# Zeroing of the sorted rows in sixteen pieces from the first context loop, and tile loops written out

## The chip, the cores and the metric

The kernel runs on one core of a Trainium2 chip. The metric is the device time of one execution in microseconds. Times inside the profile count from the first instruction of the span.

## What is computed

A four-layer transformer block on x of 32 sequences of 64 tokens with 256 features (2048 rows). Each layer adds a gated cross-attention to a context of 32 x 64 x 128, and then a gated mixture of eight experts of which each token uses its best two:

```python
x = x + jnp.tanh(g_xattn[0]) * _L0_xattn_ref(_layernorm(x), ctx_1024, ...)
x = x + jnp.tanh(g_ffn[0])   * _L0_ffn_ref(_layernorm(x), ...)
...
x = x + jnp.tanh(g_xattn[3]) * _L3_xattn_ref(_layernorm(x), ctx_1024, mask, ...)
x = x + jnp.tanh(g_ffn[3])   * _L3_ffn_ref(_layernorm(x), ...)
```

The attentions differ in heads and in what is done to queries and keys: layer 0 normalises 16 narrow heads and has a second set of weights for the last 16 keys, layer 1 has 16 heads of 128 with a root-mean-square norm, layer 2 has 32 heads of 8 with rotary positions, layer 3 has a mask. The experts have hidden sizes 128, 176, 256 and 16. All is in float32.

## The kernel before, in words

The program is written engine by engine: each stage is a block in which SyncE (SP), PE, ScalarE (ACT), GpSimd (POOL) and VectorE (DVE) each have a list of instructions and wait for semaphores. The next block begins when all engines are through with this one. The rows of x stay in SBUF as 16 tiles of 128 rows. The eight stages run in the order l0x, l0f, l1x, l1f, l2x, l2f, l3x, l3f (x for attention, f for experts). The first (l0x) and third (l2x) attention are `narrow_attention`; the second (l1x) is `normed_attention` and the fourth (l3x) `masked_attention`.

**Tile loops.** In the attention stages each engine's work on one tile is a function `tile(i)`, and `over_tiles` (line 51) runs it over the 16 tiles. Tile 0 is written out, the tiles from 1 on are a loop on the engine with its counter in a register, and the last `tail` tiles (1 to 3, by what a tile does for the tiles after it) are written out again. In a loop the semaphore values that are waited for and the addresses of a tile are worked out from the counter by register instructions. The last stage loops over four groups of four tiles in the same way. The three large expert stages have no loops: all their tiles are written out.

```python
    body(0)
    with eng.Fori(1, n - tail) as i:
        body(i)
    for i in range(n - tail, n):
        body(i)
```

**Context loads.** SP's part of each attention is `load_contexts` (line 857): in tile i it loads the context of tile i + 1 (`c_tok`, line 848) once PE has turned tile i, and in tile 0 it then issues the loads of the next stage's weights (`load_next`, through line 142).

**Sorted rows.** The three large expert stages sort the tokens by expert. GpSimd scatters the normalised rows into `expert_rows`, a table in DRAM of 19456 rows; the experts read it in tiles of 128 rows, and rows that no token fills must be numbers. So the table is zeroed once. In the block that prepares the first attention (`run_l0x`, from line 1998), GpSimd makes the head masks, clears 2048 columns of `attn_w` that this stage doesn't use (line 2012), tells ScalarE of it, and goes on with constants for the sorting (`earlier`, `tile_starts`, `tile_ids`, lines 2015 to 2021) and masks for this stage (to line 2026). ScalarE then issues 19 DMAs of 1 MB from the cleared columns into the table (`fill_rows`, line 393). In the same block PE turns six small rows, and VectorE prepares biases (to line 2047). The first expert stage waits on `zero_fill` before it loads the next weights and before it scatters (lines 466 and 662).

Ahead of that, the setup block (from line 251) loads x and the first weights, and GpSimd writes constants.

Of the kernel before, what the change touches and what calls it, by code (L numbers as in the profile page):

```python
# [12 lines left out]
F32 = mybir.dt.float32  # L13
U32 = mybir.dt.uint32
I32 = mybir.dt.int32
U8 = mybir.dt.uint8
ALU = mybir.AluOpType
# [3 lines left out]
P = 128  # L21
# [29 lines left out]
def over_tiles(eng, body, tail=1, n=TILES):  # L51

    body(0)
    with eng.Fori(1, n - tail) as i:
        body(i)
    for i in range(n - tail, n):
        body(i)
# [15 lines left out]
def flamingo_kernel(nc, io, out, parts):  # L73
    ctx = ExitStack()
    with ctx:
# [174 lines left out]

        with nc.Block() as block:
# [15 lines left out]
            @block.gpsimd  # L267
            def _(pool):
                pool.memset(ident[:, :], 0.0).then_inc(setup, 1)
                pool.memset(ones[:, :], 1.0).then_inc(setup, 1)  # L270
                pool.memset(c_even[:, :, :], 0.0).then_inc(setup, 1)
                pool.memset(c_odd[:, :, :], 0.0).then_inc(setup, 1)
                pool.memset(minus_half[:, :], -0.5).then_inc(setup, 1)
                pool.memset(ln_eps[:, :], LN_EPS).then_inc(setup, 1)
                pool.memset(rms_eps[:, :], P * LN_EPS).then_inc(setup, 1)
                pool.memset(head_eps[:, :], 16 * 1e-6).then_inc(setup, 1)
                pool.iota(iota8[:, :], [[1, EXPERTS]], base=0, channel_multiplier=0,
                          allow_small_or_imprecise_dtypes=True).then_inc(setup, 1)
                pool.wait_ge(setup, 9)
                pool.affine_select(out=ident[:, :], in_=ident[:, :], compare_op=ALU.not_equal, fill=1.0, base=0,  # L280
                                   pattern=[[-1, P]], channel_multiplier=1).then_inc(setup, 1)

# [93 lines left out]
        SLOT_CAP = BATCH * SEQ  # L376
        SLOT_TILES = 2 * BATCH * SEQ // P + EXPERTS - 1
        FILL = 2048
        FILL_ROWS = P * FILL // DIM
        SLOT_ROWS = -(-((EXPERTS - 1) * SLOT_CAP + SLOT_TILES * P) // FILL_ROWS) * FILL_ROWS  # L380
        expert_rows = nc.dram_tensor("expert_rows", (SLOT_ROWS, DIM), F32).ap()
        fills = SLOT_ROWS // FILL_ROWS
        zero_fill = ctx.enter_context(nc.semaphore("zero_fill"))
        route_consts = ctx.enter_context(nc.semaphore("route_consts"))
        earlier = sb("earlier", [P, P])
        slots = sb("slots", [P, TILES, 2], U32)
        shares = sb("shares", [P, 2, TILES])
# [12 lines left out]
        def moe_part(layer, key, hid, nw):  # L400
# [62 lines left out]
            with nc.Block() as block:  # L463
                @block.sync
                def _(sp):
                    sp.wait_ge(zero_fill, 16 * fills)
# [163 lines left out]
                def _(pool):  # L630
# [31 lines left out]
                    pool.wait_ge(zero_fill, 16 * fills)  # L662
# [145 lines left out]
        tile_starts = sb("tile_starts", [P, EXPERTS, TILES])  # L808
        tile_ids = sb("tile_ids", [P, SLOT_TILES])

# [446 lines left out]
        def masked_attention(layer, key, m, w2, score_scale):  # L1257
# [20 lines left out]
            with nc.Block() as block:  # L1278
# [127 lines left out]
                def _(pool):  # L1406
# [5 lines left out]
                    over_tiles(pool, tile, tail=2)  # L1412

                @block.vector
                def _(dve):
# [63 lines left out]
                    over_tiles(dve, tile, tail=2)  # L1479
# [56 lines left out]
        def narrow_attention(layer, key, hd, wq, wo, k_weights, v_weights, keys_main):  # L1536
# [50 lines left out]
            with nc.Block() as block:  # L1587
# [5 lines left out]
                def _(pe):  # L1593
# [121 lines left out]
                    over_tiles(pe, tile, tail=3)  # L1715
# [5 lines left out]
                def _(act):  # L1721
# [83 lines left out]
                    over_tiles(act, tile, tail=3)  # L1805
# [3 lines left out]
                def _(pool):  # L1809
# [23 lines left out]
                    over_tiles(pool, tile, tail=3)  # L1833

                @block.vector
                def _(dve):
# [139 lines left out]
                    over_tiles(dve, tile, tail=3)  # L1976
# [25 lines left out]
        def run_l0x():  # L2002
# [4 lines left out]
            with nc.Block() as block:  # L2007
                @block.gpsimd
                def _(pool):
                    step = in_turn(pool, made)  # L2010
                    make_masks(pool, step, hd)
                    step(pool.memset(attn_w[:, 8192:8192 + FILL], 0.0))
                    pool.sem_inc(route_consts, 1)
                    step(pool.memset(o_all[:, 1536:2304], 0.0))
                    step(pool.memset(earlier[:, :], 1.0))
                    step(pool.affine_select(out=earlier[:, :], in_=earlier[:, :], compare_op=ALU.is_ge, fill=0.0, base=-1,
                                            pattern=[[1, P]], channel_multiplier=-1))
                    step(pool.iota(tile_starts[:, :, :], [[SLOT_CAP, EXPERTS], [P, TILES]], base=0, channel_multiplier=0,
                                   allow_small_or_imprecise_dtypes=True))
                    step(pool.iota(tile_ids[:, :], [[1, SLOT_TILES]], base=0, channel_multiplier=0,  # L2020
                                   allow_small_or_imprecise_dtypes=True))
# [86 lines left out]
        def run_l3f():  # L2108
# [43 lines left out]
            with nc.Block() as block:  # L2152
# [57 lines left out]
                def _(dve):  # L2210
# [54 lines left out]
                    over_tiles(dve, group, tail=2, n=GROUPS)  # L2265
# [140 lines left out]
```

## Time and profile before

| | us |
|---|---|
| median of three runs | 2320.58 (2317.28 to 2322.22) |
| the profiled execution | 2319.88 |
| its span, first to last instruction | 2318.1 |

| stretch of the profiled execution | from, us | to, us |
|---|---|---|
| start to first LayerNorm of l0x | 0 | 44.1 |
| loop of l1x, from PE's first back edge to its last | 621.5 | 1035.6 |
| loop of l3x, the same | 1932.9 | 2208.5 |

Times are microseconds. PE is TensorE's matmul, PEld its weight load, DVE VectorE, ACT ScalarE, POOL GpSimd, SP SyncE; a q behind an engine's name means its queue: instructions that wait, branch, do register work or issue DMAs, and leave the engine idle. A row of the timeline has start, duration, engine, line, operation, out<-in by the program's names, how many such instructions are merged into it, and in brackets the idle time of the engine before it and what ended that. L12 is line 12 of the kernel.

### The profile page before, as it was taken

The page shows a single profiled execution, that of the slowest core. Times are in us where ns is not written, and L with a number is a line of the kernel's source. Part 1 is how long each engine was busy: PE and PEld are TensorE (multiplying, and loading weights), DVE is VectorE, ACT ScalarE, POOL GpSimd, SP SyncE. Part 2 cuts the span into 40 slices and gives each one's busy share as a digit, 9 for nine tenths or more (in the row PEclk, how much of TensorE's full clock was granted, in tenths as well). Part 3 has the DMA queues.
Part 4 walks back from the last instruction along what each step waited for, and adds up shares of the span by engine and source line. Part 5 has one row for each costly group of instructions (what it writes and reads, how often), then busy time and mean ns, then how long its engine had stood idle before and what let it go on. Part 6 is the DMA issues. An engine that isn't in the chain of part 4 may idle for free. (4 is left out here: it accounts for less than half of the span.)

```text
span 2318.1 us, 36405 instructions
## 1 busy us (share of the span) xinstructions
PE 1774.2 (77%) x11236; PEld 1281.2 (55%) x11236; DVE 1307.3 (56%) x3027; ACT 655.8 (28%) x1428; POOL 712.0 (31%) x986
## 2 busy tenths in 40 slices
PE   1688875845899999998497177777579459999986
PEld 0355544633566666665375144444446259999975
DVE  0688873434666666665333488888433345555554
ACT  0243330422333433332032133334023112222211
POOL 1565637132333333333701433333620320000000
PEclk9788875877999999998599588889579779999997
DMA  9300013433000000001132410000422210000001
GB/s 344 122 5 3 5 51 114 129 117 102 6 7 7 6 7 5 7 6 28 65 102 94 124 46 3 3 3 2 139 81 89 84 35 9 10 10 8 9 5 37
DMA packets 102715, 117.48 MB, mean 51 GB/s; under 512 B 19680, under 2 KB 92778, under 8 KB 99434
## 3 DMA queue, kind: packets, MB, share of 16 engines
q1 hardware_dynamic: 88182, 70.99, 9.8%
q0 software_dynamic: 9216, 25.18, 3.2%
q10 hardware_dynamic: 5236, 20.32, 2.3%
q8 instruction: 39, 0.64, 0.1%
q14 instruction: 42, 0.34, 0.1%
HBM read 66.51 MB, written 49.94 MB: 50 GB/s over the span
## 5 line engine op out<-in xcount | busy, mean ns | idle before, releaser
L677 POOL DMA_INDIRECT E<-expert_rows,slots x96 | 90.9, 947 | 343.4 <-DMA expert_rows<-o_all 315.1
L1641 PE MATMUL bank_s<-qk_all,o_all 128*64 128x512 f32 x384 | 141.4, 872 | 64.8 <-DVE E L1891 42.7
L549 PE MATMUL bank_p<-ffn_w,E 128*128 x468 | 171.5, 490 | 0.0
L1581 POOL TENSOR_TENSOR qk_all<-o_all,head_mask 128x512 f32<-128x512 f32 (+1 forms) x64 | 111.1, 1756 | 159.1 <-ACT o_all L1745 126.7
L202 POOL TENSOR_TENSOR var<-mv,ln_eps 128x1 f32<-128x1 f32 x64 | 17.5, 273 | 411.7 <-DVE mv L184 411.7
L1155 POOL TENSOR_TENSOR rnorm<-ssq_e,minus_half 128x4 f32<-128x4 f32 x128 | 128.9, 1007 | 10.1
L767 DVE COPY PT<-bank_s 128x128 f32<-128x128 f32 (+2 forms) x117 | 44.3, 379 | 154.9 <-PE bank_s L559 154.9
L1153 POOL TENSOR_TENSOR ssq_e<-ssq,rms_eps 128x4 f32<-128x4 f32 x128 | 26.9, 210 | 332.2 <-DVE ssq L1167 332.2
L1167 DVE TENSOR_REDUCE ssq<-stage 128x4 f32<-128x512 f32 x128 | 87.8, 686 | 70.2 <-ACT stage L1097 64.1
L982 PE MATMUL bank_p<-attn_w,xcT 128*128 128x512 f32 x256 | 124.6, 610 | 0.6 <-ACT xcT L1090 0.6
L1295 PE MATMUL bank_p<-xcT,attn_w 128*128 128x128 f32 x1024 | 123.6, 280 | 1.2 <-ACT xcT L1371 1.2
L1295 PEld LDWEIGHTS bank_p<-xcT,attn_w 128*128 128x128 f32 x1024 | 120.1, 195 | 3.6 <-ACT xcT L1371 1.8
L1174 DVE TENSOR_TENSOR qn<-bank_p,rnorm 128x512 f32<-128x512 f32 x128 | 88.1, 689 | 60.1 <-POOL rnorm L1155 57.9
L1032 PE MATMUL bank_y<-attn_w,o_all 128*128 128x256 f32 x512 | 118.4, 380 | 0.8 <-DVE o_all L1203 0.8
L1032 PEld LDWEIGHTS bank_y<-attn_w,o_all 128*128 128x128 f32 x512 | 97.2, 190 | 33.6 <-issue 21.5
L1346 PE MATMUL bank_y<-attn_w,o_all 128*128 128x256 f32 x512 | 113.1, 379 | 0.0
L1097 ACT ACTIVATE stage<-bank_p 128x512 f32<-128x512 f32 x128 | 76.3, 596 | 115.5 <-PE bank_p L982 104.4
L993 PE MATMUL bank_t<-ident,qn 128*128 128x128 f32 x512 | 83.0, 285 | 32.8 <-DVE qn L1174 31.8
L1759 ACT ACTIVATE E<-E 128x512 f32<-128x512 f32 x96 | 60.5, 630 | 167.9 <-DVE E L1891 167.9
L1346 PEld LDWEIGHTS bank_y<-attn_w,o_all 128*128 128x128 f32 x512 | 97.3, 190 | 13.2
L658 POOL DMA_INDIRECT expert_rows<-qk_all,slots x96 | 96.0, 1000 | 27.4 <-issue 27.0
L1641 PEld LDWEIGHTS bank_s<-qk_all,o_all 128*64 128x64 f32 x384 | 30.4, 178 | 132.6 <-DVE E L1891 63.0
(314 smaller groups left out, 4071.2 us busy)
## 6 DMA issues: line engine op xcount, KB each, us to landing
expert_rows<-attn_w ACTq DMA_DIRECT2D x19, 1024.0 KB, 16.8
E<-expert_rows SPq DMA_DIRECT2D x117, 128.0 KB, 2.0
expert_rows<-o_all SPq DMA_DIRECT2D x117, 128.0 KB, 1.7
c_tok<-in_ctx_dram SPq DMA_DIRECT2D x64, 64.0 KB, 1.8
attn_w<-in_L_xattn_Wq_dram SPq DMA_DIRECT2D x2, 2048.0 KB, 7.7
attn_w<-in_L_xattn_Wo_dram SPq DMA_DIRECT2D x2, 2048.0 KB, 16.4
ffn_w<-in_L_ffn_wi_dram SPq DMA_DIRECT2D x4, 512.0 KB, 14.7
c_even<-in_ctx_dram SPq DMA_DIRECT2D x32, 64.0 KB, 2.3
```

What stands on the lines that cost most here:

```text
L549: mm = pe.matmul(bank_p[j % 2][:, 0:2 * hid], x_inT[:, j % 2, k, :], ffn_w[:, bass.ds(experts[j] * (2 * hid) + k * EXPERTS * 2 * hid, 2 * ...
L658: pool.indirect_dma_start(out=expert_rows, out_offset=bass.IndirectOffsetOnAxis(ap=slots[:, i, n:n + 1], axis=0), in_=xn_r[:, i, :], in_of ...
L677: pool.indirect_dma_start(out=y_pair[:, i % 4, n, :], out_offset=None, in_=expert_rows, in_offset=bass.IndirectOffsetOnAxis(ap=slots[:, i, ...
L982: mm = pe.matmul(bank_p[0][:, :], xcT[:, k, :], wq[:, k, cols], start=(k == 0), stop=(k == KC - 1))
L1032: mm = pe.matmul(bank_y[:, 0:DIM], OT[:, h, :], w2[:, h, :], start=(h == 0), stop=(h == 15))
L1155: pool.tensor_tensor(rnorm[:, c], ssq_e[:, c], minus_half[:, 0:4], ALU.pow).then_inc(sem(rn), 1)
L1167: dve.tensor_reduce(ssq[:, 4 * j:4 * j + 4], stage[:, j % 2, :].rearrange("p (h d) -> p h d", h=4), AX, ALU.add).then_inc(sem(sqs), 1)
L1174: dve.tensor_tensor(qn[:, j % 2, :].rearrange("p (h d) -> p h d", h=4), bank_p[j % 2][:, :].rearrange("p (h d) -> p h d", h=4), rnorm[:, 4 ...
L1295: mm = pe.matmul(bank_p[j % 2][:, h * P:(h + 1) * P], m[:, k, 4 * j + h, :], xcT[:, k, :], start=(k == 0), stop=(k == KC - 1))
L1346: mm = pe.matmul(bank_y[:, 0:DIM], OT[:, 8 * g + h, :], w2[:, 8 * g + h, :], start=(g == 0 and h == 0), stop=(g == 1 and h == 7))
L1581: eng.tensor_tensor(kb[:, f, b, :, :], qkT_n[:, 2 + f, b * SEQ:(b + 1) * SEQ].unsqueeze(1).broadcast_to([P, in_half, SEQ]), head_mask[:, 0 ...
L1641: mm = pe.matmul(bank_s[g % 2][rows, :], qkT_n[:, f, rows], kb[:, f, b, h0:h0 + 8, :], start=True, stop=True)
```

## The change

The zeroing moves from ScalarE's list in the preparing block to SP's list in the first attention: SP issues one piece behind the context load of every tile. A piece has 2432 instead of 2048 columns, and there are 16 of them instead of 19; the table keeps its 19456 rows. The clearing of the source columns (now 2432) and the constants for the sorting move to GpSimd's part of the setup block, and the semaphore between GpSimd and ScalarE goes. All loops in `over_tiles` are replaced by writing all tiles out, so that the counter is a number everywhere.

```diff
-def over_tiles(eng, body, tail=1, n=TILES):
-    body(0)
-    with eng.Fori(1, n - tail) as i:
-        body(i)
-    for i in range(n - tail, n):
+def over_tiles(eng, body, n=TILES):
+    for i in range(n):
         body(i)
...
+        FILL = SLOT_ROWS * DIM // P // TILES
...
+        def fill_rows(queue, i):
+            rows = expert_rows.rearrange("(p n) d -> p (n d)", p=P)
+            queue.dma_start(rows[:, bass.ds(i * FILL, FILL)], attn_w[:, 8192:8192 + FILL]).then_inc(zero_fill, 16)
...
             @block.gpsimd
             def _(pool):
...
+                pool.memset(earlier[:, :], 1.0).then_inc(setup, 1)
+                pool.iota(tile_starts[:, :, :], ...).then_inc(setup, 1)
+                pool.iota(tile_ids[:, :], ...).then_inc(setup, 1)
+                pool.memset(attn_w[:, 8192:8192 + FILL], 0.0).then_inc(setup, 1)
+                pool.wait_ge(setup, 14)
+                pool.affine_select(out=earlier[:, :], in_=earlier[:, :], ...).then_inc(setup, 1)
...
-        def fill_rows(queue):
-            rows = expert_rows.rearrange("(p n) d -> p (n d)", p=P)
-            for c in range(fills):
-                queue.dma_start(rows[:, c * FILL:(c + 1) * FILL], attn_w[:, 8192:8192 + FILL]).then_inc(zero_fill, 16)
...
-                    sp.wait_ge(zero_fill, 16 * fills)
+                    sp.wait_ge(zero_fill, 16 * TILES)
...
-                    pool.wait_ge(zero_fill, 16 * fills)
+                    pool.wait_ge(zero_fill, 16 * TILES)
...
                 if first(i):
                     load_next(sp, key)
+                if key == "l0x":
+                    fill_rows(sp, i)
...
-                    step(pool.memset(attn_w[:, 8192:8192 + FILL], 0.0))
-                    pool.sem_inc(route_consts, 1)
                     step(pool.memset(o_all[:, 1536:2304], 0.0))
-                    step(pool.memset(earlier[:, :], 1.0))
-                    step(pool.affine_select(out=earlier[:, :], ...))
-                    step(pool.iota(tile_starts[:, :, :], ...))
-                    step(pool.iota(tile_ids[:, :], ...))
                     step(pool.memset(key_side[:, :, :], 1.0))
...
-                @block.scalar
-                def _(act):
-                    act.wait_ge(route_consts, 1)
-                    fill_rows(act)
```

In all calls of `over_tiles` the argument `tail` goes; nothing else changes there.

## Rows read from the trace of the kernel before

**Rows 1.** The page, its first line.
```profile
span 2318.1 us, 36405 instructions
```
**Rows 2.** Timeline of the first 52 us, the steps around the preparing block.
```profile
14.75 0.10 POOL L1985 MEMSET head_mask<- 128x8 f32 x1 [12.28 <-POOLq L251]
...
16.02 1.80 POOL L2012 MEMSET attn_w<- 128x2048 f32 x1
...
17.89 0.15 DVE L2047 TENSOR_SCALAR norm_cols<-norm_cols 128x3 f32<-128x3 f32 x1
17.90 25.73 ACTq L393 DMA_DIRECT2D expert_rows<-attn_w  x19
...
20.61 0.28 POOL L2026 TENSOR_SCALAR_AFFINE_SELECT key_side<-key_side 2x128 f32<-2x128 f32 x1
44.05 8.13 SPq L848 DMA_DIRECT2D c_tok<-in_ctx_dram  x2
44.10 0.43 DVE L182 BATCH_NORM_STATS2 st<-x 128x6 f32<-128x256 f32 x1 [26.06 <-PEq L2007]
...
46.27 0.69 PE L214 MATMUL bank_t<-ident,xn 128*128 128x128 f32 x2 [29.44 <-DVE xn L191]
...
51.34 0.48 PE L217 MATMUL bank_t<-ident,c_tok 128*128 128x128 f32 x1 [4.37 <-DMA c_tok<-in_ctx_dram]
```
**Rows 3.** The page's DMA issues: count, KB each, median us to landing.
```profile
c_tok<-in_ctx_dram SPq DMA_DIRECT2D x64, 64.0 KB, 1.8
```
**Rows 4.** Timeline of SP's queue in tile 0 of the first attention.
```profile
53.53 16.24 SPq L142 DMA_DIRECT2D ffn_w<-in_L_ffn_wi_dram  x4
69.82 1.68 SPq L142 DMA_DIRECT2D ffn_w<-in_L_ffn_wo_dram  x1
71.85 1.69 SPq L848 DMA_DIRECT2D c_tok<-in_ctx_dram  x1
```
**Rows 5.** Timeline of PE, where it turns tile 2's context.
```profile
89.01 0.27 PE L217 MATMUL bank_t<-ident,c_tok 128*128 128x128 f32 x1
```
**Rows 6.** DMA view from 44 to 76 us, rate in 40 slices.
```profile
GB/s 420 410 420 410 430 387 412 458 373 461 430 410 461 399 420 353 393 458 394 453 370 452 391 442 369 467 392 369 250 166 337 344 290 290 292 289 290 293 319 346
```
**Rows 7.** Line 54, the loop: PE's branches, min/median/max ns, first and last start.
```profile
L54 PEldq COMPARE_BRANCH  x54: 76/208/237, 109.8 to 2298.5; - x54
```
**Rows 8.** Windows over the 13 repeated turns of l1x and l3x: busy us (instructions).
```profile
621.50:1035.60 414.10, 384.73 (x2329) 253.15 (x2325) 265.81 (x495) 160.86 (x273) 135.95 (x234) 1.00 0.02 6
1932.90:2208.50 275.60, 275.60 (x2432) 254.07 (x2431) 150.17 (x336) 65.06 (x117) 8.86 (x24) 1.00 0.03 9
```
**Rows 9.** Timeline of POOL, first and eighth job of l1x's tiles 14 and 15.
```profile
1007.90 0.20 POOL L1153 TENSOR_TENSOR ssq_e<-ssq,rms_eps 128x4 f32<-128x4 f32 x1 [8.33 <-DVE ssq L1167]
...
1030.14 0.20 POOL L1153 TENSOR_TENSOR ssq_e<-ssq,rms_eps 128x4 f32<-128x4 f32 x1 [1.59 <-DVE ssq L1167]
1039.60 0.20 POOL L1153 TENSOR_TENSOR ssq_e<-ssq,rms_eps 128x4 f32<-128x4 f32 x1 [8.17 <-DVE ssq L1167]
...
1061.67 0.20 POOL L1153 TENSOR_TENSOR ssq_e<-ssq,rms_eps 128x4 f32<-128x4 f32 x1 [1.59 <-DVE ssq L1167]
```
**Rows 10.** Timeline of DVE in l2x: ahead of the loop, and at a back edge.
```profile
1326.41 0.41 DVE L191 TENSOR_SCALAR xn<-x,mv,rstd 128x256 f32<-128x256 f32 x1 [0.94 <-POOL rstd L205]
1326.85 0.43 DVE L182 BATCH_NORM_STATS2 st<-x 128x6 f32<-128x256 f32 x1
...
1409.46 0.43 DVE L182 BATCH_NORM_STATS2 st<-x 128x6 f32 x1 [0.16 <-DVE xn L191]
```
**Rows 11.** DMA queues from 1906.5 to 1908.5: packets, MB, share of 16 engines.
```profile
q8 instruction: 1, 0.02, 3.5%
```
**Rows 12.** Timeline of PE around that packet, in l3x's tile 0.
```profile
1906.31 2.84 PE L1295 MATMUL bank_p<-xcT,attn_w 128*128 128x128 f32 x24
```
**Rows 13.** Windows, the written-out start of l0f.
```profile
325.00:520.00 195.00, 118.50 (x571) 93.52 (x567) 77.78 (x329) 46.69 (x140) 73.89 (x135) 0.69 0.36 121
```
**Rows 14.** DMA queues of the same stretch.
```profile
q8 instruction: 6, 0.10, 0.2%
```

More of the change, by code:

```diff
@@ L248, in load_l0x_vectors @@
                      io["L0_xattn_" + name].rearrange("(a b d) -> a b d", a=1, b=1).broadcast_to([1, P // hd, hd]))
+        SLOT_CAP = BATCH * SEQ
+        SLOT_TILES = 2 * BATCH * SEQ // P + EXPERTS - 1
+        SLOT_ROWS = -(-((EXPERTS - 1) * SLOT_CAP + SLOT_TILES * P) // (P * 8)) * P * 8
+        FILL = SLOT_ROWS * DIM // P // TILES
+        expert_rows = nc.dram_tensor("expert_rows", (SLOT_ROWS, DIM), F32).ap()
+        zero_fill = ctx.enter_context(nc.semaphore("zero_fill"))
+        earlier = sb("earlier", [P, P])
+        slots = sb("slots", [P, TILES, 2], U32)
+        shares = sb("shares", [P, 2, TILES])
+        tile_starts = sb("tile_starts", [P, EXPERTS, TILES])
+        tile_ids = sb("tile_ids", [P, SLOT_TILES])
+        def fill_rows(queue, i):
+            rows = expert_rows.rearrange("(p n) d -> p (n d)", p=P)
+            queue.dma_start(rows[:, bass.ds(i * FILL, FILL)], attn_w[:, 8192:8192 + FILL]).then_inc(zero_fill, 16)
         with nc.Block() as block:
@@ L281, in _ @@
                                    pattern=[[-1, P]], channel_multiplier=1).then_inc(setup, 1)
+                pool.memset(earlier[:, :], 1.0).then_inc(setup, 1)
+                pool.iota(tile_starts[:, :, :], [[SLOT_CAP, EXPERTS], [P, TILES]], base=0, channel_multiplier=0,
+                          allow_small_or_imprecise_dtypes=True).then_inc(setup, 1)
+                pool.iota(tile_ids[:, :], [[1, SLOT_TILES]], base=0, channel_multiplier=0,
+                          allow_small_or_imprecise_dtypes=True).then_inc(setup, 1)
+                pool.memset(attn_w[:, 8192:8192 + FILL], 0.0).then_inc(setup, 1)
+                pool.wait_ge(setup, 14)
+                pool.affine_select(out=earlier[:, :], in_=earlier[:, :], compare_op=ALU.is_ge, fill=0.0, base=-1,
+                                   pattern=[[1, P]], channel_multiplier=-1).then_inc(setup, 1)
             @block.scalar
@@ L806, in moe_part @@
             block_ends()
-        tile_starts = sb("tile_starts", [P, EXPERTS, TILES])
-        tile_ids = sb("tile_ids", [P, SLOT_TILES])
         router = sb("router", [P, 4, KC, EXPERTS])
@@ L1411, in _ @@
                     pool_rstd(pool, s, 1)
-                    over_tiles(pool, tile, tail=2)
+                    over_tiles(pool, tile)
                 @block.vector
@@ L1478, in _ @@
                     dve_layernorm(dve, s, 1)
-                    over_tiles(dve, tile, tail=2)
+                    over_tiles(dve, tile)
                     for n in range(4):
@@ L1714, in _ @@
                     project_qk(1)
-                    over_tiles(pe, tile, tail=3)
+                    over_tiles(pe, tile)
                     values(TILES - 1)
@@ L1804, in _ @@
                     square(1)
-                    over_tiles(act, tile, tail=3)
+                    over_tiles(act, tile)
                     copy_oT(TILES - 1)
@@ L1832, in _ @@
                         norm(1)
-                    over_tiles(pool, tile, tail=3)
+                    over_tiles(pool, tile)
                 @block.vector
@@ L1975, in _ @@
                         dve.wait_ge(x_rest_in, 16)
-                    over_tiles(dve, tile, tail=3)
+                    over_tiles(dve, tile)
                     copy_o(TILES - 1)
@@ L2011, in _ @@
                     make_masks(pool, step, hd)
-                    step(pool.memset(attn_w[:, 8192:8192 + FILL], 0.0))
-                    pool.sem_inc(route_consts, 1)
                     step(pool.memset(o_all[:, 1536:2304], 0.0))
-                    step(pool.memset(earlier[:, :], 1.0))
[L2016 to L2021, printed above, removed]
                     step(pool.memset(key_side[:, :, :], 1.0))
@@ L2264, in _ @@
                         group_apply(dve, s, g)
-                    over_tiles(dve, group, tail=2, n=GROUPS)
+                    over_tiles(dve, group, n=GROUPS)
                 @block.sync
```

12 lines of the change are left out of this document (removed).

## The prediction

> **What bounds the kernel now.** One core runs eight stages in a row, and the engines meet at the end of each block, so what the change is worth has to be read stage by stage. I read the page first [rows 1]: a span of 2318.1 us. The profiled execution took 2319.88 us, 1.78 us more than its span, and the median of the three runs is 2320.58, 0.70 us above that execution. The sum below is made against the span; 1.78 and 0.70 are added at the end.
>
> Then I read the timeline of the first 52 us [rows 2]. The small block that prepares the first attention stage has little to do: VectorE ends its last step at 17.89 + 0.15 = 18.04 us, GpSimd at 20.61 + 0.28 = 20.89. But ScalarE's queue starts 19 zeroing DMAs at 17.90 and needs 25.73 us to issue them, until 43.63. A block ends when all engines are through, and VectorE's first LayerNorm starts at 44.10, after 26.06 us of idleness that a queue instruction at the block's line ends. So the issue of the DMAs, not their data, sets the start. The second effect is in the same rows: PE turns xn at 46.27 and then waits 4.37 us for the context tile, which was asked for at 44.05 and is used at 51.34, over 7 us later, where the median of these loads is 1.8 us from issue to landing [rows 3]: it lies behind the zeroing traffic on the DMA engines.
>
> For the loops I read the queue instructions of line 54 and what the engines show at a back edge, against the last tile of each stage, which is written out already.
>
> **The change, part by part.**
>
> *The zeroing leaves the preparing block.* The 25.73 us of issue go. What is late next is VectorE (18.04); GpSimd loses 1.80 us of memset and the steps of the routing constants there and then ends near 17.7. From ScalarE's end to VectorE's start the block took 44.10 - 43.63 = 0.47 us; the same after 18.04 gives 18.51. Gain: 44.10 - 18.51 = **25.6 us**, a term read straight from two rows.
>
> *The constants and the memset in the setup block.* The memset grows to 2432 columns, 1.80 x 2432 / 2048 = 2.1 us; with the two iotas, the memset of the triangle and its select I reckon 3.2 us on GpSimd. Its next instruction after the setup block waits 12.28 us until 14.75 [rows 2], so this costs nothing; without that cover it would be 3.2 us.
>
> *The first context tile.* With no zeroing in flight it should land 1.8 us after issue [rows 3], while PE's two transposes before it end some 2.9 us after the same start (46.27 + 0.69 - 44.05). So the 4.37 us go: **4.4 us**. Ends: 0, if something else holds that load, and 4.4.
>
> *The zeroing in SP's queue.* Sixteen pieces of 128 x 2432 floats, 1.25 MB each instead of 1.05. One issue is 25.73 / 19 = 1.35 us for 2048 columns, 1.6 us for 2432 by proportion. In tile i SP issues the load of c_tok(i+1), then the piece i, then waits for tile i+1 to be turned. Behind the piece stands only the load of c_tok(i+2), a tile later, so 1.6 us of issue and a few us of data are hidden in every tile but the first. In tile 0 the weights of the next stage stand ahead: SP issues them from 53.53 to 71.50, and c_tok(2) at 71.85 [rows 4]; PE uses c_tok(2) at 89.01 [rows 5]. The load stands 17.2 us early; the piece takes 1.6 of that, and its data and the last megabyte of weights some 8 us more (2.3 MB at 290 GB/s, an estimate from the rate of the last slices in which the zeroing and these weights ran together [rows 6]). Cost: 0.
>
> Here the trace shows the zeroing and the context load, issued by two engines, delaying each other: 7 us instead of 1.8. The Trainium skill ("DMA: Bandwidth & Descriptors", section "Issuing engines are not separate DMA queues") says that DMAs from different engines run on the same 16 engines and interleave, and that a second issuing engine saves only the time to initiate. By that page a load that meets a piece is as late as before, so with it the sum would keep the 25.6 us and lose the 4.4; by the order of SP's queue the first load stands ahead of every piece, and the sum keeps both. The trace agrees with the page on the interleaving, and differs on issue time, which the page calls usually small: here it is 25.73 us.
>
> *The loops.* A loop costs register work and a branch at its back edge: PE's branch takes 208 ns at the median [rows 7]. What of it is exposed differs by stage. In the fourth stage (masked attention) PE is busy for all of the 275.60 us of 13 repeated turns [rows 8], 21.2 us each: its branch runs ahead in the queue, so 0. In the second attention stage GpSimd's first job of a tile waits 8.33 us in a looped tile and 8.17 in the last, written-out tile, and from the first to the eighth job a looped tile takes 1030.14 - 1007.90 = 22.24 us, the written-out one 1061.67 - 1039.60 = 22.07 [rows 9]. That is 0.16 to 0.33 us per tile; the last tile also leaves out a LayerNorm, so part of the second half is not the loop's. I take 0.22 x 14 tiles = 3.0 us. In the third attention stage VectorE's first job of a tile starts 0.16 us after the previous one ended, while the same pair without a loop follows at 1326.85 - (1326.41 + 0.41) = 0.03 [rows 10]: 0.13 x 12 = 1.5 us. In the first stage this job isn't the one waited for; I take 0. Sum: **4.5 us**. Ends: 0, and 0.33 in all 52 looped tiles, 17.2 us. I stay near the low end because the two tightest stages show the smallest differences. The last stage's loops have four turns; nothing.
>
> *The longer program.* Every written-out tile has to be fetched. One fetch of PE's instructions takes 3.5% of 16 engines' 2 us, 1.1 us [rows 11]. Around it, PE runs 24 matmuls from 1906.31 on as one piece of 2.84 us [rows 12]: the fetch was hidden, in the densest stage, in code that is written out already. Cost: 0; far end below.
>
> Sum: 2318.1 - 25.6 - 4.4 - 4.5 = 2283.6 us of span; + 1.78 + 0.70 = **2286 us**.
>
> **Rivals.**
>
> *A. Loops cost more than the tail shows* (all 17.2 us are exposed): 2286 - 12.7 = 2273. For: the third and first stage run through VectorE and GpSimd with many short waits, each with register work. Against: [rows 9] is the direct comparison. Chance 0.10.
>
> *B. The start gain is not all kept*: the zeroing on SP delays c_tok in tile 0, or the two unsteady stages (one and three) fall into a slower rhythm. If the 4.4 us don't come and c_tok(2) is late by as much again, 2286 + 8.8 = 2295. For: SP's queue is a single line with 18 us of weight issue ahead. Against: the 17.2 us of slack [rows 4, 5]. Chance 0.12.
>
> *C. Slower than before: the fetches of PE's written-out code are exposed.* Place: PE in the second and fourth attention stage, each block of instructions. In straight code PE ran 571 + 567 matmuls and loads [rows 13] with 6 fetches [rows 14], 190 per fetch. The 13 repeated turns of the two stages hold 2329 + 2325 and 2432 + 2431 [rows 8]; written out these are 9,517, 50 fetches, 55 us. 2286 + 55 = 2341. It turns the gain from 0.7 us exposed per fetch (34.5 / 50). Against: [rows 12]. Chance 0.04.
>
> *D. The change doesn't do what it says*: the block ends no earlier than GpSimd did, because its steps, not the issue, hold it. With GpSimd's old end the start is at 20.89 + 0.47 = 21.36, 2.9 us later than in the sum: 2289. Against: 1.80 us of memset and four routing steps leave that queue. Chance 0.04.
>
> **How the numbers follow.** The forecast has 0.70 and alone would range from 2281 to 2291 (loops between 0 and 9 us). Two of ten may fall outside, so the range reaches down to A and up to B: 2273 to 2297. A measurement of this kernel can tell about 0.2%, 4.6 us, from no change. Forecast, A, B and D are all faster by more than that, 0.96; C gives slower 0.04. Two hundredths of the first go to no change, for fetches exposed at about the 0.7 us where C turns: faster 0.94, same 0.02, slower 0.04.
>
> **What would show it.** In the changed profile, right: the first LayerNorm at 18 to 19 us; PE's c_tok transposes without a DMA wait; SP issuing a 1.2 MB piece after each c_tok load; tiles of the second attention stage at 31.5 to 31.8 us, of the fourth at 21.2; instruction packets of PE's queue up by 50 or more with no PE gap at them. Wrong: a c_tok wait in tile 2; PE idle with no releaser at regular distances; a first LayerNorm after 22 us; looped stages shorter by over 0.35 us per tile.

## The result, and the profile after

The changed kernel takes 2268.05 us in the median of 4 runs (2266.12 to 2273.0), the kernel before 2320.65 beside it: a ratio of 0.9778 (95% interval 0.976 to 0.9797). It is faster, as forecast, but by 53 us and not 35; the forecast of 2286 is 18 us too high, and its range ended at 2273. The profiled execution took 2267.73 us. One execution of a later version (E15) took 2826 us where its other three took 2267 to 2269, a slow run that is left out of its ratio.

The page of the changed kernel, its first line, one DMA queue, and three groups of DMA issues (KB each, median us from issue to landing), against [rows 1, 3]:

```profile
span 2266.0 us, 32791 instructions
...
q8 instruction: 95, 1.56, 0.3%
...
expert_rows<-attn_w SPq DMA_DIRECT2D x16, 1216.0 KB, 4.6
...
c_tok<-in_ctx_dram SPq DMA_DIRECT2D x64, 64.0 KB, 1.9
...
ffn_w<-in_L_ffn_wi_dram SPq DMA_DIRECT2D x4, 512.0 KB, 6.1
```

The span is 52.1 us shorter. To see where, I cut both traces at the same eight instructions: the first and the last time that TensorE turns queries and keys in stages one and three (l0x, l2x), and in stages two and four (l1x, l3x) its first projection matmul and one of the last tile's, the same in both. The stretches in us, worked out from the starts of these instructions:

```
stretch                         before    after   change   forecast
start to first turn of l0x       72.05    41.65   -30.4     -30.0
l0x, first to last turn         244.66   242.16    -2.5       0
to l1x                          237.92   238.00    +0.1       0
l1x                             493.43   487.16    -6.3      -3.0
to l2x                          279.52   280.36    +0.8       0
l2x                             272.09   255.45   -16.6      -1.5
to l3x                          301.64   301.75    +0.1       0
l3x                             310.94   310.95     0.0       0
to the end                      105.89   108.51    +2.6       0
```

The start came out as forecast. What was missed lies in the attention stages with loops: 3.3 us in the second, and 15.1 in the third, the largest miss by far. (The 2.5 us of the first and the 2.6 at the end are within what versions with the same code there differ by; see below.)

The timeline of the changed kernel's start, against [rows 2, 4]:

```profile
18.28 3.50 SPq L851 DMA_DIRECT2D c_tok<-in_ctx_dram  x2
18.33 0.43 DVE L179 BATCH_NORM_STATS2 st<-x 128x6 f32<-128x256 f32 x1 [0.32 <-PEq L2012]
...
20.50 0.69 PE L211 MATMUL bank_t<-ident,xn 128*128 128x128 f32 x2 [3.53 <-DVE xn L188]
...
20.99 0.42 PE L214 MATMUL bank_t<-ident,c_tok 128*128 128x128 f32 x1
...
22.30 4.06 SPq L139 DMA_DIRECT2D ffn_w<-in_L_ffn_wi_dram  x4
...
28.11 2.01 SPq L264 DMA_DIRECT2D expert_rows<-attn_w  x1
34.07 0.34 SPq L851 DMA_DIRECT2D c_tok<-in_ctx_dram  x1
...
34.45 0.45 SPq L264 DMA_DIRECT2D expert_rows<-attn_w  x1
```

The first LayerNorm stands at 18.33 us in place of 44.10, and TensorE turns the context right behind xn, without the 4.37 us of waiting. SP issues a piece behind each context load in 0.43 to 0.45 us, but for the first, which stands behind the weights and takes 2.01; the four weight loads take 4.06 us in place of 16.24.

Now the third attention stage. Its windows and VectorE's waits from the start of tile 2 to that of tile 12, kernel before:

```profile
1361.80:1549.20 187.40, 144.13 (x1192) 87.50 (x1191) 166.15 (x210) 71.89 (x150) 71.48 (x50) 0.85 0.01 4
...
DVE smax L1888 <- PE bank_s L1641: 9.0, 19, 0.8
DVE ssum L1910 <- ACT E L1759: 7.0, 10, 0.7
DVE st L182 <- DVE xn L191: 1.6, 10, 0.2
DVE mv L184 <- DVE st L182: 1.6, 10, 0.2
```

(A window's columns: its us, then busy us and instructions of PE, PEld, DVE, ACT and POOL, then the granted clock, the DMA share and GB/s. A wait's: us in total, times, longest.) The same for the changed kernel, ten tiles from the start of tile 3 on, behind its long first ones:

```profile
1341.50:1512.00 170.50, 138.24 (x1193) 82.51 (x1192) 159.60 (x210) 71.49 (x151) 71.49 (x50) 0.90 0.02 5
...
DVE ssum L1915 <- ACT E L1764: 7.0, 10, 0.7
```

Before, ten tiles took 187.4 us, by turns near 18.1 and 19.5. After, each takes 17.04. VectorE sets this pace: in the changed kernel its only wait of over 0.1 us for another engine is that for the last exponentials, 0.70 us a tile. Before, it also waited 19 times for scores of TensorE, 9.0 us, and 3.2 us for its own results, where 1.5 remains (a gap of 0.145 us in each tile). The 1.69 us that a tile lost, 18.74 less 17.05, are by the two windows 1.04 of VectorE's idle time (0.90 for scores, 0.14 at the loop's two gaps) and 0.65 of its busy time. Most of the latter is one operation, the first spread of the keys: 1.84 us and 2.4 to 2.7 by turns before, 1.75 after.

Why the scores were late is in TensorE's timeline of one tile, kernel before, and in the windows around its two score rows:

```profile
1463.58 1.94 PE L1641 MATMUL bank_s<-qk_all,o_all 128*64 128x512 f32 x8 [0.61 <-DVE qk_all L1581]
1468.97 3.59 PE L1641 MATMUL bank_s<-qk_all,o_all 128*64 128x512 f32 x8 [3.45 <-DVE E L1891]
...
1463.50:1465.60 2.10, 1.94 (x8) 0.48 (x8) 2.07 (x6) 0.29 (x1) 0.61 (x1) 1.00 0.00 0
1468.90:1472.60 3.70, 3.63 (x9) 0.75 (x10) 2.69 (x5) 1.51 (x3) 0.00 (x0) 0.54 0.00 0
```

The same in the changed kernel:

```profile
1417.41 3.36 PE L1646 MATMUL bank_s<-qk_all,o_all 128*64 128x512 f32 x8 [0.61 <-DVE qk_all L1586]
1422.66 1.08 PE L1646 MATMUL bank_s<-qk_all,o_all 128*64 128x512 f32 x4 [1.90 <-DVE E L1896]
1423.98 1.08 PE L1646 MATMUL bank_s<-qk_all,o_all 128*64 128x512 f32 x4 [0.24 <-DVE E L1896]
...
1414.40:1417.80 3.40, 2.79 (x70) 2.33 (x70) 3.40 (x3) 1.81 (x4) 3.40 (x2) 1.00 0.02 5
1417.80:1421.20 3.40, 2.96 (x8) 0.49 (x4) 3.19 (x10) 0.00 (x0) 0.33 (x3) 0.50 0.00 0
1421.20:1424.60 3.40, 1.70 (x8) 0.45 (x8) 3.30 (x6) 1.26 (x2) 0.55 (x1) 1.00 0.00 0
```

In both, TensorE spends part of the tile at the lower of its two levels (granted clock 0.5 of full speed, 1.2 GHz). Before, that stretch falls on score groups 3 and 4, at 1468.97, after 3.45 us in which TensorE stood idle; there VectorE waits for each group. Its rows for groups 3 and 4, kernel before:

```profile
1470.90 0.69 DVE L1888 TENSOR_REDUCE smax<-bank_s 128x8 f32<-128x512 f32 x1 [0.66 <-PE bank_s L1641]
...
1472.60 0.69 DVE L1888 TENSOR_REDUCE smax<-bank_s 128x8 f32<-128x512 f32 x1 [0.29 <-PE bank_s L1641]
```

After, it falls on groups 1 and 2, at 1417.41, which are ready before VectorE asks for them, and groups 3 and 4 run at 2.4 GHz. From tile 3 to tile 13 every tile of the changed kernel has one such stretch, of 3.4 us, 8.0 to 8.2 us behind its turn of queries and keys. So a first reading: the loops cost little by themselves, but their rhythm put TensorE's slow stretches where they hurt. That had to be tested against the plainer one, that loops are dear.

### The profile page after: what moved, and what is told of

It reads as the page before. It is cut to its first block and busy times, and to the rows that moved or that the text cites. A ratio compares the mean times of both kernels' runs of the same rounds, so it can differ in the third digit from the quotient of the medians.

```text
span 2266.0 us, 32791 instructions
## 1 busy us (share of the span) xinstructions
PE 1764.7 (78%) x11236; PEld 1276.2 (56%) x11236; DVE 1298.9 (57%) x3027; ACT 656.8 (29%) x1428; POOL 712.9 (31%) x986
## 3 DMA queue, kind: packets, MB, share of 16 engines
q1 hardware_dynamic: 90486, 90.91, 12.2%
## 5 line engine op out<-in xcount | busy, mean ns | idle before, releaser
L199 POOL TENSOR_TENSOR var<-mv,ln_eps 128x1 f32<-128x1 f32 x64 | 17.5, 274 | 380.3 <-DVE mv L181 380.3
```

## The experiments

All were timed beside the kernel before (its medians 2318.5 to 2321.7); intervals are 95%. "Tile" is the mean over tiles 2 to 12 of the third attention stage: 18.74 us before, 17.15 after (the last of its long first tiles is among them).

**E1 and E2: the two parts alone.** E1 has the new zeroing and the loops of before in every stage (but for SP's list in the first, which carries the pieces); E2 has the old zeroing and no loops.

```diff
 E1, the changed kernel:
+def over_tiles(eng, body, n=TILES, tail=0):
+    body(0)
+    with eng.Fori(1, n - tail) as i:
+        body(i)
+    for i in range(n - tail, n):
+        body(i)
 E2, the kernel before:
-    body(0)
-    with eng.Fori(1, n - tail) as i:
-        body(i)
-    for i in range(n - tail, n):
+    for i in range(n):
         body(i)
```

> The zeroing as changed, all tile loops kept as loops but SP's in the first attention. Theory (the parts add, and the loops themselves cost the rest): the first LayerNorm at 18.3 us, 30.4 us gained by the end of the first turn, the tiles of the second attention at 31.87 us, those of the third still at 18.1 to 19.5; 2320.6 - 30 = about 2290 us. Rival (the third attention got its gain from starting 36 us earlier, by how the stretches of lower clock fall on its tiles): its tiles at 17.05 us and about 2274 us, with the loops still there.

> The kernel before with all loops written out, the zeroing as before. Theory: the first LayerNorm at 44.1 us, tiles of the second attention at 31.5 us, of the third at 17.05, 22 us gained: about 2298 us. Rival (position of the clock's stretches): the second attention gains its 6 us, the third stays at 18.1 to 19.5 us per tile: about 2313 us.

Measured: E1 2291.45 us (ratio 0.9874, 0.9847 to 0.9901), E2 2297.76 (0.9905, 0.9881 to 0.9929). The zeroing is worth some 27 us, the loops some 21, together 48 of the 53 that both gave. (E1's start is 30.6 us shorter, as in the changed kernel; its last stage came out 6.9 us longer than before.) In E1 the stage's tiles go 18.1 and 19.5 by turns for most of the stage, as before; in E2 they take 17.0 to 17.1 from tile 3 on, but for one group of three (18.9, 17.8 and 18.0). So it is the loops that count there, and not when the stage begins, which was the rival.

**E3 and E4: one stage's loops put back.** The changed kernel with the loops of all engines back in the third (E3) or the second (E4) attention stage.

```diff
 E3, where key == "l2x":
-                    over_tiles(pe, tile)
+                    over_tiles(pe, tile, tail=3)
 (act, pool and dve the same, sp with tail=1)
 E4, in the second stage:
-                    over_tiles(pe, tile)
+                    over_tiles(pe, tile, tail=1)
 (act, pool, dve and sp the same)
```

> The changed kernel with the five loops of the third attention put back. Theory: its tiles go back to a mean of 18.7 us, 16.6 us lost: about 2285 us. Rival (position): its tiles stay at 17.05 to 17.3 us, about 2270 us.

> The changed kernel with the five loops of the second attention put back. Theory: its tiles go from 31.49 back to 31.87 us, 14 x 0.38 = 5.4 us lost, and the third attention stays at 17.05: about 2273.5 us. Rival (position): the third attention starts 5.4 us later and leaves its fast rhythm: up to 2290 us.

Measured: E3 2280.26 us (0.9826, 0.98 to 0.9852), E4 2271.75 (0.9792, 0.9768 to 0.9816). E3's stage is back at 272.4 us and tiles of 18.67; that the whole gave 12 us and not 17 lies in its last stage, which was 4.2 us shorter than the changed kernel's for another reason (see the end). E4's second stage is back at 492.8 us. Its third keeps tiles of 17.05 but for one group of three like that of E2; the rival, a third stage thrown out of its rhythm by a later start, does not hold.

**E5 to E8: whose loop, and is it the delay?** E5, E6 and E7 put back, in the third stage, the loop of VectorE, of TensorE, or those of the other three queues. E8 has no loop but one more VectorE operation at the head of each tile of that stage.

```diff
 E8:
+        idle = sb("idle", [P, 32])
...
                     def tile(i):
+                        if key == "l2x":
+                            dve.tensor_scalar(idle[:, :], minus_half[:, :], 1.0, None, ALU.mult)
                         if not within(i, 3):
                             ln_stats(dve, s, i + 3)
```

> The changed kernel with VectorE's tile loop of the third attention stage put back, all else written out. Theory: in this stage VectorE sets the pace (17.04 us a tile, no wait but 0.70 us for the exponentials); the loop's 0.13 us before the statistics make every tile later, TensorE's 3.4 us at the lower clock leaves the first two score groups, where nothing waits for it, and falls on groups 3 and 4, where VectorE waits 0.75 and 0.29 us; so this loop alone brings back all that the four loops cost together: 2280 us, tiles that alternate near 18.1 and 19.5 us. Rival 1: the cost lies in another engine's loop (TensorE's or ScalarE's), and this loop costs its own 0.13 us a tile: 2268 + 12 x 0.13 = 2270 us, tiles of 17.2 us. Rival 2: the loops add up, a quarter each: 2271 us.

> The changed kernel with TensorE's tile loop of the third attention stage put back. Theory (VectorE's loop sets the rhythm): TensorE has over 3 us a tile to spare in this stage, so nothing: 2268 us, tiles of 17.05 us. Rival 1: TensorE's own register work shifts its matmuls against its low-clock stretches and brings the long tiles back: 2280 us, tiles near 18.1 and 19.5 us.

> The changed kernel with the loops of ScalarE, GpSimd and SyncE put back in the third attention stage, those of VectorE and TensorE written out. Theory: ScalarE's register work before the exponentials lies on the 0.70 us for which VectorE waits, 0.07 us a tile as in the second attention stage, so 2268 to 2270 us and tiles of 17.05 to 17.12 us. Rival: any later exponentials tip the rhythm too: 2280 us.

> The changed kernel, all loops written out, with one extra VectorE operation on a 128x32 scratch tile (about 0.11 us of its time) at the head of each tile of the third attention stage, where the loop's register work was. Theory: the delay alone, without any loop, tips the stage into the long tiles: 2278 to 2280 us, tiles near 18.1 and 19.5 us. Rival: what costs is the loop itself (register operations, branch, the first instructions after it), and a delay costs just its own length: 2268 + 13 x 0.11 = 2269.5 us, tiles of 17.15 us.

Measured: E5 2284.07 us (0.9835, 0.9818 to 0.9853; tile 18.68), E6 2277.37 (0.9803, 0.9783 to 0.9822; tile 17.84), E7 2276.83 (0.9802, 0.9785 to 0.9819; tile 18.30), E8 2265.41 (0.976, 0.9743 to 0.9776; tile 17.41). Three of the four (E6, E7 and E8) went against the theory as I had put it. Not VectorE's loop alone brings long tiles: so do the three loops of E7 together, and TensorE's, though TensorE has time to spare, and VectorE's own pace in E6, where no wait for scores comes between, is 17.00 us. So these costs don't add up by engine: 16, 9 and 9 us apart, 12 together. And the extra operation of E8 cost nothing that shows in the time. The trace says why: VectorE's statistics there wait for its own xn, begun just before; they start 0.44 us behind it with the extra operation and without, and the undisturbed tiles take 17.03 us (the mean of 17.41 comes from one group of three like that of E2). So E8 had delayed nothing, and did not test what it was meant to.

**E9 to E11: fill TensorE's idle places, and delay in earnest.** If the slow stretches make the long tiles, then taking them away must make loops cheap (E10), and a true delay without any loop must make tiles long (E11).

```diff
 E9 (nothing looped), E10 (third stage looped as in E3):
+                    def keep_busy(n, bank):
+                        for _ in range(n if key == "l2x" else 0):
+                            pe.matmul(bank[:, 0:DIM], ident[:, :], wo[:, 0, :], start=True, stop=True)
                     def score(i):
+                        keep_busy(2, bank_s[0])
                         for g in range(chunks):
+                            if g == 2:
+                                keep_busy(2, bank_t[1])
 E11 (nothing looped):
                             copy_o(i - 1)
+                        if key == "l2x":
+                            dve.tensor_scalar(idle[:, :], minus_half[:, :], 1.0, None, ALU.mult)
                         shift(i, 0)
```

> The changed kernel, with four extra matmuls a tile in the third attention stage whose result nothing reads, 256 columns each as in the output projection: two ahead of score group 1, two between groups 2 and 3, where TensorE stands idle. Theory: what makes tiles of this stage long is TensorE's stretches at the lower clock; if the idle places are filled, the granted clock stays at the upper level, all tiles take VectorE's own 17.04 us, the two of 18.1 us at the start go too, and the time is 2268 - 2 = 2266 us. Rival 1: the low stretches do not go away, 2268 us. Rival 2: the extra matmuls hold the scores up, 0.4 us a tile or more: over 2274 us.

> The third attention stage's loops put back (the kernel that took 2280 us) and the same four extra matmuls a tile. Theory: without low stretches the loops cost what they cost by themselves, 17.33 us a tile as in the one looped tile without waits for TensorE: 2268 + 12 x 0.29 = 2271.5 us. Rival: the loops make the long tiles in another way (register work of TensorE, late semaphores), and the tiles stay near 18.1 and 19.5 us: 2280 us.

> The changed kernel, all written out, with the same 128x32 scratch operation on VectorE as in the run before, but behind the copy of the attention output, where no wait of VectorE for itself can hide it: 0.1 us a tile in earnest. Theory: the tiles of 17.04 us hold only because the low stretch comes back at the same place of every tile; with 17.15 us it drifts to the later score groups, and long tiles come in between: 2274 to 2284 us with not one loop put back. Rival: a delay costs its own length, 2268 + 13 x 0.1 = 2269.5 us, and the loops cost because they are loops.

Measured: E9 2268.37 us (0.9776, 0.9754 to 0.9797), E10 2269.36 (0.9776, 0.9752 to 0.98), E11 2279.15 (0.982, 0.9799 to 0.9842). Tiles 2 to 12 of E9, its window and waits:

```profile
1324.00:1494.40 170.40, 144.64 (x1273) 94.06 (x1272) 159.55 (x210) 71.44 (x151) 71.53 (x50) 1.00 0.02 5
...
DVE ssum L1929 <- ACT E L1778: 7.0, 10, 0.7
```

E10, loops and fillers:

```profile
1321.40:1499.20 177.80, 150.47 (x1273) 96.22 (x1272) 163.22 (x210) 71.67 (x151) 71.55 (x50) 0.96 0.01 4
...
DVE smax L1907 <- PE bank_s L1660: 2.3, 6, 0.6
```

E11, a delay and no loop:

```profile
1319.20:1500.90 181.70, 141.87 (x1193) 86.64 (x1192) 163.59 (x221) 71.95 (x151) 71.52 (x50) 0.87 0.02 5
...
DVE smax L1901 <- PE bank_s L1654: 6.7, 13, 0.8
```

With TensorE filled, the granted clock is 1.00, no tile waits for scores, and each takes 17.04. With all loops back but TensorE filled, the undisturbed tiles take 17.32 to 17.34: the loops' own price is 0.29 us a tile. Twice two slow stretches in a row still came in, and each pair made two tiles long, 18.6 and 18.1. With a delay of 0.08 us in the undisturbed tiles (17.12) and no loop, the tiles are 17.1 to 19.6 us again, 18.16 in the mean: 0.08 us of work cost 1.0 us a tile. The looped versions show the same pattern (see the last section). E9's expectation held for its stage (252.5 us in place of 255.5), not for the time, which stayed at 2268: other stages were as much longer in its profile (l1x 1.3 us, the stretch to l3x 1.7, l0x 1.6; the last 2.4 shorter). In the same way E10's median is only 1 us above E9's, with a third stage 8.3 us longer in the profile: its first attention stage, the stretch behind it and its last stage were together 5.6 us shorter than E9's. So what is said of the third stage rests on the stage in the profiles, and not on differences of 1 or 2 us between medians.

**E12: ScalarE's loop alone in the second stage.**

```diff
                     copy_x(0)
-                    over_tiles(act, tile)
+                    over_tiles(act, tile, tail=1)
                     exps(TILES - 1, 1)
```

> The changed kernel with ScalarE's loop alone put back in the second attention stage. Theory: of the 0.38 us a tile that writing out gave there, ScalarE's register operations are 0.14 us (two gaps of 74 and 76 ns) and its back edge some more, as its first copy of a tile is what TensorE waits for: 0.14 to 0.31 us x 15 = 2.1 to 4.6 us, 2270 to 2272.5 us. Rival: it is TensorE's back edge that counts, and ScalarE's is hidden: 2268 us.

Measured: 2271.74 us (0.9796, 0.9769 to 0.9824). The stage's tiles, from first projection to first projection over 14 tiles, take 31.57 us in place of 31.48: 0.08 of the 0.38, below the theory's 0.14. The time seems to say more, but the same trace has a stage of 488.5 us, 1.3 above the changed kernel's, and 2.6 us more in the third stage, from one group of three like that of E2.

**E13: the fillers in the kernel before.** The lines of E9 in the kernel before, with all its loops and the late zeroing.

> The kernel before, all its loops and the late zeroing as they were, with four extra matmuls a tile in the third attention stage. Theory (the low stretches of TensorE make the long tiles, not the loops): most tiles take 17.33 us, the stage shrinks from 272 us to about 260 us as it did with the loops put back in the changed kernel, and the time falls from 2319 to 2307 us. Rival: in the kernel before something else holds the stage (late transfers, register work), and the time stays at 2319 us.

Measured: 2310.31 us (0.9957, 0.994 to 0.9974), the stage 263.15 us in place of 272.09. Tiles 2 to 12:

```profile
1356.80:1536.00 179.20, 151.89 (x1273) 96.86 (x1271) 163.51 (x211) 72.04 (x151) 71.50 (x50) 0.95 0.01 4
...
DVE smax L1895 <- PE bank_s L1648: 3.0, 7, 0.7
```

So 9 of the third stage's 16.6 us are to be had without touching a loop, by four matmuls that nothing needs. Three such pairs of slow stretches remained, each with two long tiles; by their lengths these six tiles are some 6 us over 17.33, more than the 3 us between 2310 and the 2307 expected.

**E14: TensorE's loop alone in the second stage** (as E12, with pe in place of act).

> The changed kernel with TensorE's loop alone put back in the second attention stage. Theory: of 0.38 us a tile ScalarE's loop holds 0.08, so TensorE's back edge and its register operations hold 0.2 to 0.3 us: tiles of 31.7 to 31.8 us in place of 31.49, the stage 3 to 4.5 us longer, 2271 to 2272.5 us. Rival: neither loop does it alone, the 0.38 us need both late at once: under 0.1 us a tile here too, 2268 to 2269 us.

Measured: 2273.11 us (0.9805, 0.9788 to 0.9821), tiles of 31.71 us in place of 31.48, the stage 491.4. As expected, TensorE's loop holds most, 0.23 of the 0.38 us, and ScalarE's 0.08; the last 0.07 need more than one of them, or lie in a loop that was not put back alone.

**E15: the first stage too.** E9 and four fillers in the first attention stage, ahead of the second group of the weighted sum.

```diff
                         for g in range(chunks):
+                            if split and g == 1:
+                                keep_busy(4, bank_t[1])
                             weigh_values(i, g)
```

> The changed kernel with the extra matmuls in the third attention stage and four more in the first one, in the 2.3 us for which TensorE waits between the two groups of the weighted sum. Theory: the low stretches of the first stage (6.8 or 3.4 us in nearly every tile) go too and all its tiles take 15.8 us: 15 x 0.33 = 5 us less in that stage, 3 us less in the third, 2260 to 2264 us. Rival 1: what is saved is lost again where the low stretches of other stages fall, as the time of the run with the third stage filled says (its stage 3 us shorter, its time the same): 2266 to 2269 us. Rival 2: the extra matmuls, at the lower clock, hold up the weighted sum: over 2270 us.

Measured: 2268.88 us (0.978, 0.976 to 0.98). The first stage's window, the changed kernel first, then E15:

```profile
41.60:283.80 242.20, 197.53 (x1162) 122.28 (x1162) 197.23 (x432) 93.28 (x232) 145.82 (x100) 0.83 0.19 76
```

```profile
41.60:281.60 240.00, 199.54 (x1274) 133.85 (x1274) 194.53 (x432) 92.30 (x232) 145.69 (x100) 0.96 0.19 77
```

Most of the slow stretches went (82.5 us to 20.5 between first and last turn, clock 0.83 to 0.96), but the stage gave 2.2 us, not 5. Of these, 2.0 lie in its first tile (17.5 to 15.5 us), which E2, E5, E8, E11 and E14 have at 15.6 to 15.9 without a filler there; so no gain from these four fillers is shown. Four tiles of 16.3 to 16.6 us are left, and in each a slow stretch of 3.4 us begins within 0.6 us of the turn. The next stretch was 2.8 us longer in the profile than the changed kernel's, and the time stayed where it was: the first rival. No version beat the changed kernel by more than the runs scatter; E8's 2265.41 comes with an operation that does nothing, so I don't count it as one.

## Why the prediction was wrong

**Right: the start.** "The zeroing leaves the preparing block" and "The first context tile", 25.6 + 4.4 = 30.0 us, measured 30.4 to the first turn. VectorE's LayerNorm was forecast at 18.51 and stands at 18.33. Rival D needed it at 21.4 us and is out. E1, with the zeroing alone, has the same start (41.5 us).

**Right in sign, wrong in size: SP's issue.** "1.6 us by proportion" was 0.45 us at 34.45 (2.01 for the first piece): the 1.35 us per issue [rows 2] belonged to 19 DMAs issued back to back, and with the zeroing gone from beside them the weights' issue shrank from 16.24 to 4.06 us [rows 4] as well. The cost on the path was 0, as taken.

**Right: the fetches.** PE's written-out code is fetched: the page's instruction packets went from 39 to 95 (q8), 19 of them over the fourth stage's 13 turns, against none before. Changed kernel, 13 turns of the second and of the fourth stage as in [rows 8], and the instruction queue over the second window:

```profile
589.00:1000.00 411.00, 384.20 (x2333) 253.95 (x2332) 266.27 (x495) 162.13 (x275) 135.94 (x234) 1.00 0.02 7
1867.90:2143.50 275.60, 275.60 (x2432) 253.97 (x2431) 149.26 (x336) 65.08 (x117) 8.87 (x24) 1.00 0.04 11
...
q8 instruction: 19, 0.31, 0.5%
```

TensorE is busy for all 275.60 us of 275.60, with as many instructions as before [rows 8]: not one fetch is exposed. Rival C is out, and so is any gain in that stage: 21.2 us a tile, as forecast.

**Mis-sized: the second stage.** "I take 0.22 x 14 tiles = 3.0 us" (the product is 3.1) measured 0.38 x 14 = 5.4. What failed here is the yardstick: GpSimd's wait in the last, written-out tile of before, 8.17 us [rows 9], was taken as the wait without a loop. In the changed kernel that wait is

```profile
969.03 0.20 POOL L1158 TENSOR_TENSOR ssq_e<-ssq,rms_eps 128x4 f32<-128x4 f32 x1 [8.01 <-DVE ssq L1172]
...
1000.51 0.20 POOL L1158 TENSOR_TENSOR ssq_e<-ssq,rms_eps 128x4 f32<-128x4 f32 x1 [8.02 <-DVE ssq L1172]
```

8.01 us against 8.33: a difference of 0.32 in place of 0.16. The last tile of before was itself reached from a loop, which may be why it shows only half; that was not tried. E14 and E12 show whose loop it is, TensorE's above all.

**The step that failed: the third stage.** "In the third attention stage VectorE's first job of a tile starts 0.16 us after the previous one ended ... 0.13 x 12 = 1.5 us" (1.6 by the product). The gap was read rightly: it is 0.03 again after. But it was taken for the whole effect, and the stage gave 16.6 us. Of the 1.69 us a tile, the loops' own price is 0.29 (E10's undisturbed tiles), and the other 1.40 comes of TensorE's time at 1.2 GHz, which the looped rhythm put on groups 3 and 4: with loops and all, keeping TensorE busy brought the mean tile from 18.67 us (E3) to 17.78 (E10), and what is left over 17.33 sits in the tiles at the two pairs of slow stretches that remained; E13 did the same in the kernel before, and a delay of 0.08 us without a loop (E11) brought it back. The prediction had named it as part of rival B, "the two unsteady stages (one and three) fall into a slower rhythm", with the sign the wrong way round: the slow rhythm was that of the kernel before, and its 18.1 and 19.5 us by turns, with 0.66 and 0.29 us of VectorE's waits for TensorE, stood in its trace unread. A range that knew this would have reached down by VectorE's waits for scores, 0.90 us x 12 = 11 us, and by the longer spread of the keys. The prediction's own sign of being wrong, looped stages shorter by over 0.35 us a tile, came in both: 0.38 and 1.69.

Rival A, the nearest in time at 2273, had every loop dear by the same price; in fact the fourth stage's cost 0, the second's 0.38 a tile, the third's 0.29 and what that set off.

Behind it stands a rule of the Trainium skill ("TensorE: Matmul & The Clock Gate", section "HAM oscillation — how this bites in real kernels"): a kernel whose TensorE keeps waiting falls to the lower clock again and again, and should be ordered so that TensorE stays busy. E9 and E13 agree: with TensorE filled, the granted clock of the tiles went from 0.90 to 1.00 and from 0.85 to 0.95, and the long tiles went or became fewer. The trace of before agrees on what precedes the fall, 3.45 us of idleness at 1465.5; that of the changed kernel differs: there TensorE had been busy for 2.79 of the 3.40 us before it, with the 64 small matmuls of the weighted sum, and had stood idle for 0.61 us at the longest.

**Not settled.** The first stage lost 2.5 us with the loops gone, of a stage whose tiles scatter between 15.8 and 17.7 us. Versions with the same written-out code there take 240.1 to 246.1 us (E11, E4), before and E13 with the same loops 244.7 and 242.4; so no effect of the loops is shown in it. In the third stage of E2, E4, E8, E12 and E14 one slow stretch, in another tile each time, lasted 10.2 us in place of 3.4 and made three tiles long, 2 to 4 us in all; why is not known. It is small beside the 10 to 19 us of E3, E5, E6, E7 and E11. Whose loop matters how in the third stage was not followed beyond E5 to E7, and E11's delay was not tried with TensorE filled. That GpSimd's later spread of the keys makes VectorE's longer is argued from their overlap in the trace and was not tried alone.

## What to carry to other kernels

A gap at a loop's back edge does not tell what writing the loop out gives: 0.13 us a tile was read in the third stage and 1.69 came, and in the fourth nothing came. Where a stage's tiles alternate in length, look first for what alternates, and if it is TensorE's granted clock at instructions that another engine waits for, a tenth of a microsecond on the path can be worth ten times as much, as in E11. Price a loop against the same stage with nothing looped; the last tile, written out, showed only half of the difference here. And filler matmuls in idle places of TensorE are a cheap way to find out whether slow stretches cost anything; here they showed it, and saved 8 us of the kernel before.

## What was not expected of the hardware

**Time follows the place of the slow stretches, not their sum.** In the third stage the changed kernel still has 56.8 us at the lower clock (sum of the granted-clock stretches from first to last turn), the kernel before 80.1, E9 6.8. E9's stage is only 3.0 us shorter than the changed kernel's; that of before is 16.6 longer. A slow stretch of 3.4 us that begins 8.0 to 8.2 us behind the turn costs a tile nothing; where one begins at 12.2 to 12.5 us and lasts 6.8, the tile takes 19.4 to 19.6 us (kernel before, E3, E5, E11).

**The last stage differs by up to 8.5 us with its slow stretches.** The stretch from the fourth stage's last cut to the end is 105.9 us before and 108.5 after, and 112.9 in E1 and 104.4 in E3, with the same matmuls. Before and E1 have one code there, with loops; after and E3 another, without. Windows of before, after, E1 and E3, in this order:

```profile
2212.20:2318.10 105.90, 77.60 (x455) 67.78 (x454) 48.82 (x200) 15.28 (x30) 4.84 (x8) 0.79 0.06 22
```

```profile
2157.50:2266.00 108.50, 80.19 (x455) 70.20 (x453) 48.81 (x200) 15.38 (x30) 4.85 (x8) 0.79 0.06 21
```

```profile
2181.20:2294.10 112.90, 84.66 (x455) 73.36 (x454) 48.83 (x200) 15.50 (x30) 4.84 (x8) 0.73 0.06 20
```

```profile
2174.30:2278.70 104.40, 75.93 (x455) 66.78 (x454) 48.89 (x200) 15.20 (x30) 4.85 (x8) 0.83 0.07 22
```

TensorE's busy time runs from 75.93 to 84.66 us with 455 matmuls each time, and the stretch follows it: by 7.0 us between the two with loops, by 4.2 between the two without. So neither the +2.6 us of the table at the top nor the 4 us by which E3 came out below its theory can be put down to the change; they are about as large as the forecast's whole term for the loops.
